# Masked graph attention: the probabilities' transpose taken from TensorE to VectorE and DMA

## The diff under test

The 16 transposes on TensorE are gone. `turn` is a VectorE transpose of a row block (128x512) that turns each 32x32 block within its 32 partitions. `move_blocks` issues 16 DMAs per graph from SBUF to SBUF. Each carries 32 partitions x 512 float32 (64 KB) to another group of 32 partitions. `high_pt` and `low_pt` then read the moved tile `p_raw` in SBUF, with the blocks permuted, where they read PSUM before. TensorE's order is scores(b), queries(b+1), values(b+1), attend(b), with scores always in the left four banks. To make room in SBUF, the mask is made in place in the tile of the adjacency matrix, and x, the residual and the output share one tile `y`, so that the store of graph b-1 precedes the load of x for graph b+1. The x^T load runs three graphs ahead. ScalarE and VectorE alternate x^T parts with q parts, and p parts with v parts. In the last two graphs scores(B-1) runs between two halves of values(B-1), attend(B-2) and attend(B-1) follow one another, and both graphs' layer norms are done chunk by chunk.

```diff
+            def move_blocks(b, first=False):
+                sp.wait_ge(turned, STEPS * b + STEPS)
                 if not first:
-                    sp.wait_ge(stored, 16 * b)
+                    sp.wait_ge(pt_lo, STEPS * b)
+                for s in range(S):
+                    for t in range(S):
+                        sp.dma_start(p_raw[Q * s:Q * s + Q, t], blocks[Q * t:Q * t + Q, s]).then_inc(moved, 16)
+            def store_and_load(b, par):
+                sp.wait_ge(out_ready, STEPS * b)
+                sp.dma_start(out_rows[b - 1], y[1 - par][:]).then_inc(stored, 16)
+                sp.wait_ge(stored, 16 * b)
+                load_x(b + 1, 1 - par)
+            def graph(b, par):
+                move_blocks(b)
+                next_adj(b)
+                next_xt(b)
+                store_and_load(b, par)
...
             def graph(b, par, first=False):
-                scores(b, par, par, first=first)
-                queries(b + 1, 1 - par, first=first)
-                transposes(b, par)
-                values(b + 1, 1 - par, 1 - par)
-                attend(b, par, par)
+                if not first:
+                    pe.wait_ge(v_lo, STEPS * b + STEPS)
+                scores(b, par, left)
+                if first:
+                    pe.wait_ge(v_lo, STEPS)
+                else:
+                    pe.wait_ge(y_ready, STEPS * b)
+                queries(b + 1, 1 - par, right)
+                pe.wait_ge(exp_done, STEPS * b + STEPS)
+                values(b + 1, 1 - par, left)
+                pe.wait_ge(q_lo, STEPS * b + 2 * STEPS)
+                for i in range(R):
+                    attend(b, par, right, p_t, i)
...
+            def high_pt(b, i, p_pair):
+                act.wait_ge(moved, MOVES * b + MOVES)
+                high(p_pair[0][:, i, :].rearrange("p (k s j) -> p s k j", k=R, s=S), p_raw[:, :, i, :, :], pt_hi)
...
+            def turn(b, i):
+                dve.wait_ge(exp_done, STEPS * b + i + 1)
+                dve.transpose(blocks[:, :, i, :, :].rearrange("p s k j -> p k s j"),
+                              probs[:, i, :].rearrange("p (k s j) -> p k s j", k=R, s=S)).then_inc(turned, 1)
...
+            def low_pt(b, i, p_pair):
+                dve.wait_ge(pt_hi, STEPS * b + i + 1)
+                split = [t[:, i, :].rearrange("p (k s j) -> p s k j", k=R, s=S) for t in p_pair]
+                low(split[1], p_raw[:, :, i, :, :], split[0], pt_lo)
...
+            def graph(b, par):
+                mask_scores(b, par, 0, left)
+                mask_scores(b, par, 1, left)
+                turn(b, 0)
+                mask_scores(b, par, 2, left)
+                turn(b, 1)
+                mask_scores(b, par, 3, left)
+                turn(b, 2)
+                turn(b, 3)
+                for e in range(C):
+                    low_xt(b + 2, par, e)
+                    low_q(b + 1, e, right)
+                for i in range(R):
+                    low_pt(b, i, p_t)
+                    low_v(b + 1, 1 - par, i, left)
+                additive_mask(b + 1)
+                inverse_sums(b, par)
+                for i in range(R):
+                    output(b, par, i, right)
+                    moments(b, par, i)
...
+            inverse_sums(B - 2, 0)
+            end_output(0, 0, left)
+            for i in range(R):
+                low_pt(B - 1, i, q_t)
+            for i in range(1, R):
+                end_output(0, i, left)
             inverse_sums(B - 1, 1)
+            for i in range(R):
+                end_output(1, i, right)
```

More of the change, by code:

```diff
@@ L23 @@
 P = 128
+Q = 32
 EPS = 1e-5
@@ L31, in graph_attention @@
     R = L // P
+    S = P // Q
     assert L == D and C == R and B % 2 == 0
@@ L34, in graph_attention @@
     STEPS = R
+    MOVES = 16 * S * S
     x_rows = x.rearrange("b (i p) d -> b p i d", p=P)
@@ L58, in graph_attention @@
         adj_raw = sb("adj_raw", [P, R, L], I32)
-        mask_add = sb("mask_add", [P, R, L])
+        mask_add = adj_raw.bitcast(F32)
         probs = sb("probs", [P, R, L])
-        resid = [sb(f"resid{k}", [P, R, D]) for k in range(2)]
+        blocks = sb("blocks", [P, S, R, R, Q])
+        p_raw = sb("p_raw", [P, S, R, R, Q])
         y = [sb(f"y{k}", [P, R, D]) for k in range(2)]
@@ L106, in graph_attention @@
         exp_done = sem("exp_done")
-        pt_ps = sem("pt_ps")
+        turned = sem("turned")
+        moved = sem("moved")
         pt_hi = sem("pt_hi")
@@ L116, in graph_attention @@
         rstd_step = sem("rstd_step")
[L117 to L123, removed]
         z_ready = sem("z_ready")
@@ L127, in graph_attention, with flat @@
         stored = sem("stored")
-        ident_zero = sem("ident_zero")
-        ident_ready = sem("ident_ready")
+        end_var = sem("end_var")
+        end_rstd = sem("end_rstd")
+        end_scaled = sem("end_scaled")
+        end_z = sem("end_z")
+        end_out = sem("end_out")
+        end_chunk_out = sem("end_chunk_out")
+        end_stored = sem("end_stored")
         const_ready = sem("const_ready")
-        w_raw = [resid[0], resid[1], y[0], y[1]]
+        def flat(t):
+            return t[:].rearrange("p s i k j -> p (s i k j)").rearrange("p (c d) -> p c d", c=C)
+        w_raw = [probs[:], flat(blocks), flat(p_raw), y[1][:]]
         w_src = [wqT, wkT, wvT, wo]
         w_part = [v[0], v[1], p_t, q_t]
+        left, right = banks[:4], banks[4:]
         early, late = range(C - 2), range(C - 2, C)
-        def half_of(group):
-            return banks[4 * (group % 2):4 * (group % 2) + 4]
         block = ctx.enter_context(nc.Block())
@@ L189, in _ @@
             load_xt(1)
+            load_x(0, 0)
             sp.wait_ge(w_lo, 4 * C)
[L191 to L196, removed]
-            graph(B - 4, 0)
[L198 to L208, removed]
+            sp.wait_ge(x_loaded, 16)
+            load_x(1, 1)
+            sp.wait_ge(xt_lo, 2 * STEPS)
+            load_xt(2)
+            move_blocks(0, first=True)
+            next_adj(0)
+            next_xt(0)
+            with sp.Fori(1, B - 5, 2) as b:
+                graph(b, 1)
+                graph(b + 1, 0)
+            graph(B - 5, 1)
+            graph(B - 4, 0)
+            move_blocks(B - 3)
+            next_adj(B - 3)
+            store_and_load(B - 3, 1)
+            move_blocks(B - 2)
+            next_adj(B - 2)
+            store_and_load(B - 2, 0)
+            move_blocks(B - 1)
+            for g in range(2):
+                for i in range(R):
+                    if g == 0 or i < R - 1:
+                        sp.wait_ge(end_out, R * g + i + 1)
+                    else:
+                        sp.wait_ge(end_chunk_out, 1)
+                    sp.dma_start(out_rows[B - 2 + g][:, i, :], y[g][:, i, :]).then_inc(end_stored, 16)
+            sp.wait_ge(stored, 16 * (B - 2))
+            sp.wait_ge(end_stored, 32 * R)
         @block.tensor
@@ L222, in cols, with scores @@
                 return slice(P * k, P * k + P)
-            def scores(b, par, half, first=False, last=False):
+            def scores(b, par, half):
                 pe.wait_ge(q_lo, STEPS * b + STEPS)
[L226 to L229, removed]
                 for i in range(R):
-                    product(half_of(half)[i], q_t, cols(i), x_t[par], s_ps)
-            def queries(b, par, first=False, chunks=range(C)):
+                    product(half[i], q_t, cols(i), x_t[par], s_ps)
@@ L234, in queries @@
+            def queries(b, par, half):
                 pe.wait_ge(xt_lo, STEPS * b + STEPS)
[L235 to L250, removed]
@@ L252, in values @@
-            def values(b, par, half, free=None, chunks=range(R)):
-                if free is not None:
-                    pe.wait_ge(*free)
-                for m in chunks:
[L256 to L276, removed]
@@ new lines, in queries, with values, attend @@
+                for e in range(C):
+                    product(half[e], m_qk, cols(e), x_t[par], q_ps)
+            def values(b, par, half, chunks=range(R)):
+                for m in chunks:
+                    product(half[m], x_t[par], cols(m), m_vo, v_ps)
+            def attend(b, par, half, p_pair, i):
+                (p_hi, p_lo), (v_hi_part, v_lo_part) = p_pair, v[par]
+                pe.wait_ge(pt_lo, STEPS * b + i + 1)
+                for j in range(R):
+                    pe.matmul(half[i][:], p_hi[:, i, cols(j)], v_hi_part[:, j, :], start=(j == 0), stop=False)
+                    pe.matmul(half[i][:], p_hi[:, i, cols(j)], v_lo_part[:, j, :], start=False, stop=False)
+                    done = pe.matmul(half[i][:], p_lo[:, i, cols(j)], v_hi_part[:, j, :], start=False, stop=(j == R - 1))
+                done.then_inc(o_ps, 1)
@@ L283, in _ @@
                     for d in range(C):
-                        bank = half_of(k)[d]
+                        bank = banks[4 * k + d]
                         pe.matmul(bank[:], a_hi[:, c, cols(d)], b_hi[:, c, :], start=(c == 0), stop=False)
@@ L290, in _ @@
```

(254 more changed lines are left out.)

111 lines of the change are left out of this document (38 added, 73 removed).

## What the kernel has to compute

```python
Q = x @ Wq; K = x @ Wk; V = x @ Wv
sc = einsum('bld,bmd->blm', Q, K) / sqrt(512)
sc = where(adj == 0, -inf, sc)          # a row with no edge: all zeros
w = softmax(sc)
y = x + einsum('blm,bmd->bld', w, V) @ Wo + bo
return layer_norm(y, gamma, beta)       # eps 1e-5
```

## The kernel as it stood

| | before |
|---|---|
| time, median of three | 1494.87 us |
| span of the profiled execution | 1494.0 us |
| TensorE busy / VectorE busy | 1480.3 us (99%) / 814.9 us (55%) |
| ScalarE busy / GpSimd busy | 479.9 us (32%) / 612.3 us (41%) |
| mean granted TensorE clock | 0.999 |
| chain that ended last | TensorE 99% of the span |
| TensorE's only wait in the table of waits | 6.3 us, once, at the start |
| first matmul starts / last attend matmul ends (chain) | 6.33 us / 1486.60 us |
| VectorE on the last row block, by the timeline | 0.75 (residual) + 0.69 + 0.18 (moments) + 0.77 us (scale by gamma) |
| issue of the first DMA on SyncE's queue (chain) | 0.38 us |

### Its profile

How to read it: one execution, slowest core, us unless ns; L and a number is a source line. 1 busy time by engine, 2 the same in 40 slices (tenths; PEclk the granted TensorE clock), 3 DMA queues, 4 the chain that set the end, 5 groups by cost and what they waited for, 6 DMA issues and landing times.

```text
span 1494.0 us, 18063 instructions
## 1 busy us (share of the span) xinstructions
PE 1480.3 (99%) x6752; PEld 1225.4 (82%) x6752; DVE 814.9 (55%) x1501; ACT 479.9 (32%) x920; POOL 612.3 (41%) x520
## 2 busy tenths in 40 slices
PE   8999999999999999999999999999999999999998
PEld 6888888888888888888888888888888888888886
DVE  5345554565654555645656545656446555456545
ACT  4223333223332233332233322233322333322323
POOL 1104553335543345533355533455433555334545
PEclk9999999999999999999999999999999999999999
DMA  6222231331322321312322213313223223133111
GB/s 258 73 85 90 80 112 56 112 112 58 111 87 82 112 105 63 112 64 104 112 68 100 104 64 112 112 56 112 76 92 112 80 88 112 56 112 113 57 57 57
DMA packets 58097, 139.43 MB, mean 93 GB/s; under 512 B 2400, under 2 KB 2400, under 8 KB 53984
## 3 DMA queue, kind: packets, MB, share of 16 engines
q1 hardware_dynamic: 58080, 139.21, 26.0%
HBM read 105.64 MB, written 33.55 MB: 93 GB/s over the span
## 4 chain that ended last, share of the span: by engine, by line
PE 99%; DVE 0%; DMA 0%; POOLq 0%; ACT 0%; issue 0%; SPq 0%; POOL 0%
PE bank L218 23%; PE bank L216 23%; PE bank L217 23%; PE bank L273 8%; PE bank L274 8%; PE bank L275 8%; PE bank L249 4%; PE bank L285 1%; PE bank L287 1%; PE bank L286 1%; DMA resid<-in_wkT 0%; DVE y L533 0%; DVE v_lo L412 0%; POOLq L40 0%; DVE y L470 0%; DVE stats L440 0%
## 5 line engine op out<-in xcount | busy, mean ns | idle before, releaser
L555 POOL TENSOR_TENSOR var_eps<-mean_var,eps 128x4 f32<-128x4 f32 x31 | 6.3, 203 | 803.0 <-DVE mean_var L443 803.0
L338 ACT ACTIVATE probs<-bank,neg_max 128x512 f32<-128x512 f32 x128 | 88.3, 690 | 620.7 <-DVE neg_max L435 620.7
L551 POOL TENSOR_TENSOR resid<-resid,bo_bc 128x512 f32<-128x512 f32 x128 | 215.4, 1713 | 35.8 <-DMA resid<-in_x 35.8
L412 DVE TENSOR_TENSOR q_t_lo<-bank,q_t_hi 128x512 fp32r<-128x512 f32 x128 | 85.7, 689 | 254.4 <-ACT q_t_hi L326 254.4
L470 DVE SCALAR_TENSOR_TENSOR y<-bank,row_inv,resid 128x512 f32<-128x512 f32 x128 | 96.0, 750 | 204.9 <-PE bank L275 204.7
L412 DVE TENSOR_TENSOR x_t_lo<-x_t_raw,x_t_hi 128x512 fp32r<-128x512 f32 x128 | 206.8, 1673 | 0.0
L273 PE MATMUL bank<-v_hi,p_t_hi 128*128 128x512 f32 x512 | 202.6, 396 | 0.0
L216 PE MATMUL bank<-m_vo_hi,x_t_hi 128*128 128x512 f32 x512 | 202.1, 395 | 0.0
L274 PE MATMUL bank<-v_lo,p_t_hi 128*128 128x512 f32 x512 | 199.6, 390 | 0.0
L218 PE MATMUL bank<-m_vo_hi,x_t_lo 128*128 128x512 f32 x512 | 199.5, 390 | 0.0
L218 PE MATMUL bank<-x_t_hi,m_qk_lo 128*128 128x512 f32 x512 | 199.4, 389 | 0.0
(11 more groups left out here) (68 smaller groups left out, 2120.8 us busy)
## 6 DMA issues: line engine op xcount, KB each, us to landing
x_t_raw<-in_xT SPq DMA_DIRECT2D x32, 1024.0 KB, 7.3
adj_raw<-in_adj SPq DMA_DIRECT2D x32, 1024.0 KB, 7.4
resid<-in_x SPq DMA_DIRECT2D x32, 1024.0 KB, 5.3
out_y<-y SPq DMA_DIRECT2D x31, 1024.0 KB, 5.1
resid<-in_wqT SPq DMA_DIRECT2D x4, 256.0 KB, 3.8
resid<-in_wkT SPq DMA_DIRECT2D x4, 256.0 KB, 4.2
y<-in_wvT SPq DMA_DIRECT2D x4, 256.0 KB, 5.6
y<-in_wo SPq DMA_DIRECT2D x4, 256.0 KB, 5.9
```

What stands on the lines that cost most here:

```text
L412: dve.tensor_tensor(dst, src, high_part.bitcast(F32), ALU.subtract).then_inc(signal, 1)
L551: pool.tensor_tensor(resid[par][:, i, :], resid[par][:, i, :], bo_bc[:], ALU.add).then_inc(resid_ready, 1)
```

## Timing with the edit

Change in run time: -3.9%.

| | before | after |
|---|---|---|
| time, median | 1494.69 us | 1436.45 us |
| lowest to highest of 4 runs each | 1494.07 to 1494.94 | 1436.22 to 1437.17 |
| ratio after / before | | 0.961, 95% interval 0.9597 to 0.9624 |
| span of the profiled execution | 1494.0 us | 1435.4 us |
| TensorE busy | 1480.3 us | 1417.0 us |

A forecast was written before the change was run, and what follows sets the result against it. TensorE, with 99% of the chain, was taken to bound the kernel: 1494.9 us less 58 us (1.8 us off each of 32 graphs) plus 6 us for a longer end gives 1443 us, range 1434 to 1460.

The forecast's parts named there:

- TensorE bounds the kernel, and runs without waits after the change: TensorE carries 99% of the chain, waits once for 6.3 us, and should run without waits in the steady state.
- The gain per graph, put at 1.8 us and 58 us in sum: In each of 32 graphs, removing the transpose stage (1.67 us) and the late matmul behind it (about 0.1 us) saves time.
- What leaves TensorE's queue leaves the time, if the replacement arrives in time: On TensorE, removed work shortens the kernel provided the turned and moved blocks are ready before attend, near 32.7 us.
- 10 us or so between the arrival of the blocks and attend: In each graph, blocks arrive at about 22 us and attend starts near 32.7, leaving some 10 us for parts of p.
- The moves, 16 issues at 0.38 us and there about 22 us into the graph: Per graph, sixteen block moves take 6 us to issue, after turns ending at about 14 us; a transfer lands in 2.1 us.
- Low parts of p from SBUF at 1.67 us instead of 0.68, VectorE at 33 to 36 us per graph: Four turns and four slower low parts raise VectorE's work from 25.5 us per graph, still below 43.6.
- The end 5 to 8 us longer, put at 6 us: Behind attend(B-2), VectorE's eight row blocks of about 2.6 us and four low parts end later past TensorE's last matmul.
- The sum: Whole kernel: 1494.9 us less 58 us of gain plus 6 us at the end gives 1443 us.
- The strongest way to slower, the moves one after another at 2.1 us each: Serial moves take 34 us, attend starts 17 us late per graph, near 1990 us in all; slower overall given 0.10.

## Review

### Why the prediction was right, and which terms were off

The prediction was 1443 us in a range of 1434 to 1460; the kernel went from 1494.69 to 1436.45 us. The main cause is that the 16 transposes left TensorE, the bottleneck, while the low parts of the probabilities came off the path that already tied with it: a graph fell from 45.49 to 43.52 us. Each of the two alone gave nearly nothing: with the transposes put back into the kernel after, in 30 of 32 graphs, it took 1490.60 us, and with the transposes left out of the kernel before 1489.89 us.

- **TensorE bounds the kernel, and runs without waits after the change.** Right. Four products of 10.88 us make the 43.52 us of a graph, and the only wait of TensorE is the 6.3 us at the start.
- **The gain per graph, put at 1.8 us and 58 us in sum.** Mis-sized: it measured 1.97 us, 63 us in sum. The transposes' own 1.67 us and the slow start behind them, about 0.1 us, were counted, and they measured so: put back into the kernel after, the transposes made a graph 1.77 us longer. Not counted was the 0.20 us per graph that attend lost before, when its weight load (the fetch of an operand ahead of the matmul) waited for VectorE's low parts of p. The prediction's own figures, 45.49 less 43.5 us, held this difference; the prediction rebuilt it from parts and lost one.
- **What leaves TensorE's queue leaves the time, if the replacement arrives in time.** The condition held in the kernel after. The prediction's 10 us or so between the arrival of the blocks and attend measured 7.7 us (729.99 to 737.73), of which 6.4 us are left once the first low part of p is made. But it did not see that this condition decides the result in the kernel before as well. With the transposes alone left out there (attend then multiplied probabilities that were not transposed), the kernel took 1489.89 us, only 5 us less, because attend started 1.86 us late in 29 graphs, waiting for VectorE. With VectorE's low parts of p also made ahead of those of x^T, it took 1432.73 us. So the order of VectorE's work is as much the cause as the removal, and the prediction gave it no part. This is shown in the kernel before; in the kernel after, where the low parts of x^T are made during queries instead, it is read from the trace.
- **The moves, 16 issues at 0.38 us and there about 22 us into the graph.** Mis-sized: issues are 0.63 us apart, 10.0 us in all, and ScalarE takes the first blocks 24.9 us into the graph (729.99 less 705.09). A move lands 2.0 us after its issue. The Trainium skill, "DMA: Bandwidth & Descriptors", section "Anatomy of one DMA — SWDGE (gpsimd) path", states a nearly constant part of about 2.0 us per DMA for DMAs issued from GpSimd; these are issued from SyncE, and 64 KB in 2.0 and 32 KB in 1.9 us look alike.
- **Low parts of p from SBUF at 1.67 us instead of 0.68, VectorE at 33 to 36 us per graph.** Wrong: 0.684 us, and VectorE is busy 842.1 / 32 = 26.3 us per graph, as the x^T parts themselves fell from 1.67 to 1.22 us. The 1.67 us is no price of reading SBUF. It goes with GpSimd's work at the same time: in one graph of the kernel after, three x^T parts, both of whose inputs are in SBUF, start at 718.41, 720.45 and 722.84 and take 1.52, 1.17 and 1.73 us while GpSimd works until 724.03, and the fourth, at 725.56, takes 0.68 us. A q part between them, at 719.85, with one input in PSUM, takes 0.68 us beside GpSimd too. The low parts of p come when GpSimd is idle.
- **The end 5 to 8 us longer, put at 6 us.** The end grew, but by 4.7 us, just under the stated 5 to 8: 12.5 us against 7.8 from the start of the last matmul. VectorE's row blocks took 2.42 us each, not about 2.6, and GpSimd's share of a row block takes as long. With one row block of the residual and moments moved into a gap of VectorE, the end came 2.4 us earlier.
- **The sum.** The gain was put 5.3 us too small and the loss at the end 1.3 us too large; both errors had the same sign, so the time came out 6.5 us below the forecast.
- **The strongest way to slower, the moves one after another at 2.1 us each.** Not so: they overlap, and only their issue is serial. How near the danger is, the kernel with 32 half-sized moves shows: 1635.06 us, 9.4% slower than before.

### What to carry to other kernels

Before an instruction is taken from the bottleneck engine, look at what the stage behind it waits for besides that engine, in the waits of the weight loads too. Here a wait of 0.3 us, too short to matter by itself, marked a second chain of equal length. Freeing TensorE alone gave 5 us, and one exchange on VectorE on top of it another 57. Where a path through many small DMAs has slack, count it in issues of the queue: 16 more of them at 0.63 us turned 6.4 us of slack into a wait of 3.7 us.

### What the runs showed of the hardware

- A late start costs more than its wait. After TensorE had stood for about 3.7 us, the granted clock was 0.50 in the next 3.73 us, and the attend stages took 12.6 to 13.75 us instead of 10.88. A start 1.86 us late in 29 graphs, in the kernel before without transposes, left the mean clock at 0.999.
- DMAs of 32 partitions within SBUF cost SyncE 0.63 us each to issue, at 64 KB and at 32 KB alike; 1 MB loads there took 0.35 to 0.41 us to issue.
- VectorE's transpose of 128x512 float32 in 32x32 blocks took 0.71 us, about what one subtraction of the same size takes (0.68).
- VectorE's float32 subtraction within SBUF took 0.68 us with GpSimd idle and up to 1.73 us beside it. The subtraction with one input in PSUM (0.68) and the transpose (0.71) took no longer beside it.
